# A graph network of four layers on one core: the one-hot matrices of four tiles built by one tensor-tensor compare

### What is the reference?

```python
h = jnp.maximum(_layernorm(x), 0.0)
# L0: sum
agg = segment_sum(h[src] + (edge_attr_64 @ We_w + We_b), dst, N);  x = x + relu(((1+eps)*h + agg) @ W1 + b1) @ W2 + b2
# L1: sum of relu messages
m = relu(concat([h[dst], h[src], edge_attr_16]) @ W_m1 + b_m1) @ W_m2 + b_m2;  agg = segment_sum(m, dst, N)
# L2: maximum
out = segment_max(h_theta[src] + (h_phi - h_theta)[dst], dst, N)
# L3: three times
h = relu(h @ w_self + (segment_sum(h[src], dst, N) / deg) @ w_neigh + b)
```

### What does the change do?

`dve_s` builds four matrices by one tensor-tensor compare, with `iota` repeated along the tiles and the four columns of receivers repeated along the 128 positions, both by stride 0. The semaphore rises by four at its end. In `sum_pass` VectorE now does four adds and then one such compare; in `lagging_adds` the order of the work is as it was.

```diff
+        iota4 = w("iota").rearrange("p (t w) -> p t w", t=1).to_broadcast([P, 4, P])
+
         def dve_s(dve, ps, i, column, js):
-            for j in js:
-                dve.tensor_scalar(out=S[:, j % U, :], in0=w("iota"), scalar1=column[:, bass.ds(i * U + j, 1)],
-                                  scalar2=None, op0=ALU.is_equal).then_inc(ps.s_ready, 1)
+            for j in js[::4]:
+                ends = column[:, bass.ds(i * U + j, 4)].rearrange("p (t o) -> p t o", o=1).to_broadcast([P, 4, P])
+                dve.tensor_tensor(out=S[:, j % U:j % U + 4, :], in0=iota4, in1=ends, op=ALU.is_equal
+                                  ).then_inc(ps.s_ready, 4)
...
                 with dve.Fori(0, NIT) as i:
                     b = dve_bases(bass.ds(i * U, U))
-                    for j in range(U):
-                        dve_add(dve, ps, b, i, [j])
-                        dve_s(dve, ps, i, rel, [j + HALF])
+                    for g in range(4):
+                        dve_add(dve, ps, b, i, range(4 * g, 4 * g + 4))
+                        dve_s(dve, ps, i, rel, range(4 * g + HALF, 4 * g + HALF + 4))
```

### What does the profiler show before the change?

The page is one execution under the profiler, slowest core; times in us unless marked ns, Lnnn a source line. Parts: engine busy times, 40 slices in busy tenths (PEclk is TensorE's granted clock), DMA queues, the critical chain, the costliest instruction groups (busy, mean ns, idle before and its releaser), DMA issues. The chain is left out here.

```text
span 13718.7 us, 227939 instructions
## 1 busy us (share of the span) xinstructions
PE 9444.9 (69%) x42998; PEld 6141.6 (45%) x42999; DVE 6109.8 (45%) x22046; ACT 1500.8 (11%) x3204; POOL 9647.0 (70%) x10092
## 2 busy tenths in 40 slices
PE   6888888888888877777765555556666665555554
PEld 5666665666666544455442222224444444222222
DVE  4333333455555456666653333334333333333333
ACT  1000002333333310000010000001000001000000
POOL 6777773777777357777747777776777775777776
PEclk5555555677777655555555555555555556555555
DMA  3333331222222112212111111112222221111111
GB/s 103 86 85 86 86 85 35 51 50 50 50 50 50 27 33 40 40 40 40 40 30 26 26 26 26 26 25 58 53 53 53 53 53 34 26 26 26 26 26 32
DMA packets 628317, 627.94 MB, mean 46 GB/s; under 512 B 359362, under 2 KB 368322, under 8 KB 628035
## 3 DMA queue, kind: packets, MB, share of 16 engines
q0 software_dynamic: 319488, 382.32, 14.8%
q1 hardware_dynamic: 308802, 245.33, 6.2%
HBM read 541.11 MB, written 80.64 MB: 45 GB/s over the span
## 5 line engine op out<-in xcount | busy, mean ns | idle before, releaser
L172 POOL DMA_INDIRECT arena<-table,idxw x9984 | 9529.3, 954 | 3287.2 <-issue 2740.6
L1007 PE MATMUL PS<-arena 128*64 128x128 f32 (+3 forms) x28300 | 6349.9, 390 | 3684.9 <-DVE agg L215 1358.5
L1007 PEld LDWEIGHTS PS<-arena 128*64 128x64 f32 (+3 forms) x28300 | 4001.3, 203 | 5840.7 <-issue 3408.7
L215 DVE TENSOR_TENSOR agg<-PS,agg 64x128 f32 (+2 forms) x9984 | 2856.7, 286 | 5623.7 <-PE PS L1007 5208.9
L206 DVE TENSOR_SCALAR arena<-W,rel 128x128 f32<-128x128 f32 x8360 | 2230.0, 281 | 9.7 <-ACTq L136 9.3
L1007 PE MATMUL PS<-W,arena 17*128 17x64 f32 (+6 forms) x5092 | 1074.3, 396 | 96.6 <-ACT arena L541 53.7
L1007 PEld LDWEIGHTS PS<-W,arena 17*128 17x128 f32 (+3 forms) x5092 | 1020.6, 303 | 185.3 <-issue 113.5
L603 ACT ACTIVATE arena<-PS 128x320 bf16<-128x320 f32 x1672 | 731.5, 437 | 1336.9 <-PE PS L1103 1327.4
L926 DVE TENSOR_TENSOR_SCAN arena<-arena,PS 64x512 f32<-64x512 bf16 x416 | 529.0, 1272 | 584.4 <-PE PS L1190 582.6
L541 ACT ACTIVATE arena<-agg 64x896 f32 (+5 forms) x70 | 65.9, 941 | 6383.1 <-PEq L275 4221.7
L1007 PE MATMUL PS<-ident_b,big 128*128 128x128 bf16 (+1 forms) x3344 | 681.6, 238 | 41.8 <-ACT arena L603 34.7
(11 more groups left out here) (98 smaller groups left out, 1961.8 us busy)
## 6 DMA issues: line engine op xcount, KB each, us to landing
arena<-table,idxw POOLq DMA_INDIRECT x9984, 2.5
arena<-ea_in SPq DMA_DIRECT2D x208, 256.0 KB, 3.0
edge_term<-arena SPq DMA_DIRECT2D x208, 256.0 KB, 2.1
arena<-edge_term SPq DMA_DIRECT2D x208, 256.0 KB
arena<-scan_mask SPq DMA_DIRECT2D x208, 128.0 KB, 3.0
idxw<-src_idx SPq DMA_DIRECT2D x1248, 4.0 KB, 1.7
arena<-ef_in SPq DMA_DIRECT2D x208, 64.0 KB
table<-arena SPq DMA_DIRECT2D x56, 224.0 KB, 1.9
```

What stands on the lines that cost most here:

```text
L172: pool.indirect_dma_start(out=ps.msg[:, j, :], out_offset=None, in_=table[ps.k], in_offset=bass.IndirectOffsetOnAxis(ap=idxw[:, j:j + 1], ...
L215: dve.tensor_tensor(out=win, in0=acc_slot(j, ps.rows), in1=win, op=ALU.add).then_inc(ps.added, 1)
L1007: return pe.matmul(out_, lhsT, rhs, start=start, stop=stop)
```

### What were the times without the change?

| what | value |
|---|---|
| median of three runs | 13,721.99 us |
| the profiled execution's own time | 13,720.5 us |
| its span in the profile | 13,718.7 us |
| mean granted clock of TensorE | 0.553 of full speed |
| busy: TensorE matmul / weight load | 9,444.9 us (69%) / 6,141.6 us (45%) |
| busy: VectorE | 6,109.8 us (45%) |
| busy: ScalarE | 1,500.8 us (11%) |
| busy: GpSimd | 9,647.0 us (70%) |

### What did the forecast say?

The prediction took GpSimd's serial gathers to bound the six edge passes. Longer holds in 3a and 3c, the maximum pass, first pass and 3b, less the second pass's gain, summed to about +270 us: 13,990 us, range 13,690 to 14,240 us.

### What happened to the run time?

Change in run time: +2.3%.

The changed kernel took 14,029.38 us (median of four runs, 14,005.69 to 14,053.58 us); the kernel before, measured beside it, 13,716.62 us (13,709.24 to 13,734.01 us). The ratio is 1.0226, with a 95% interval of 1.0201 to 1.0252: slower by 2.3%. The profiled execution's own time was 14,049.97 us, its span 14,048.2 us, with a mean granted clock of 0.551 of full speed (0.553 before).

What follows compares the result with a forecast made beforehand.

Steps and rivals of the forecast that it cites:

- GpSimd's own pace bounds the passes (12.45 of 13.72 ms), and VectorE's saving reaches nearly nothing: Six edge passes: 9984 serial gathers set the time; VectorE's some 0.4 us saved per four tiles hardly reaches the end.
- One compare of 512 columns takes 0.69 us: VectorE, per four tiles: one compare replaces four of 281 ns, its 0.69 us extended from 256 and 448 columns.
- A gather that starts under it is held until it ends, less 0.12 us, here for about 0.45 us: At gather starts: GpSimd waits for the running VectorE operation, about 0.45 us per four tiles; short ones cost up to 0.1 each.
- 3a and 3c together +175 us: Passes 3a and 3c: holds of 0.30 us per group of four against 0.09 before, +0.21 us over 832 groups.
- The first pass +62 us: First edge pass: longer holds of gathers cost +0.15 us per group of four tiles, +62 us.
- The maximum pass +58 us: Third edge pass: longer holds of gathers cost +0.14 us per group of four tiles, +58 us.
- The holds before the change: Gather delays already in the old kernel: 75 us in 3a and 3c, about 25 us in the maximum pass.
- 3b +21 us: Pass 3b: longer holds of gathers cost +0.05 us per group of four tiles, +21 us.
- The second pass gives back 42 us: Second edge pass: the shorter VectorE chain saves 0.1 us per group of four tiles, -42 us.
- The sum +270 us, 13,990 us: Whole kernel: the gains and losses of the six edge passes together add about +270 us, giving 13,990 us.
- The way to the other side: the rarer compare misses the gathers' starts: Edge passes: today's holds vanish, the second pass gains 40 us, time 13,580 us; chance of faster by over 0.2%: 0.17.

Runs made afterwards that it cites:

- the later compare: The changed kernel with two small PSUM copies between the four adds and the compare in the first pass, 3a, 3b and 3c: 14,061.65 us.

### Why was the prediction right?

**The main cause.** GpSimd sets the pace of the edge passes, and the compare of 0.68 us with both operands in SBUF lengthens gathers, above all those that start while it runs. This made the mean gather 994 ns instead of 954, 394 us in all, and the span grew by 330 us. It is shown by the run that had the change as it stands but read the row of 0 to 127 from PSUM in four of the six passes: their gathers went back to 943 to 946 ns (3a from 1723.3 to 1569.9 us), and the kernel took 13,719.85 us instead of 14,029.38, with the compare as long and as close to the gathers' starts.

The maximum pass kept the compare in that run. There the cause is shown by the run with four single-source compares in place of the wide one: its gathers took 1581.6 us, against 1669.2 us with the wide compare and 1582.1 us before, in an order of work that is the same in all three. But only 61 gathers (23 us) started while the compare ran; 270 gathers (75 us) had started 0.54 to 1.04 us before it, while the operation in front of it, a scan of 1.27 us, ran. How the compare lengthens those is open.

The Trainium skill, page "SBUF — State Buffer", section "SBUF: two separate sides", says that VectorE and GpSimd share one pair of SBUF ports under an exclusive lock, taken by a VectorE operation in a two-port mode or with two SBUF inputs, the latter only against a GpSimd operation that reads SBUF. The gather's indices (`idxw`) lie in SBUF. By that rule the compare with one operand in PSUM leaves the pair to GpSimd, and the run with the row in PSUM agrees (943 to 946 ns a gather). The page also says that whichever starts first keeps the pair for its whole instruction; a gather that started first did not keep it here, since a compare that started 0.04 us behind a gather of 0.94 us ran its usual 0.68 us and did not wait for it, and the measurement decides.

Point by point:

- *GpSimd's own pace bounds the passes (12.45 of 13.72 ms), and VectorE's saving reaches nearly nothing.* Right. The gather of 0.94 us and the 0.30 us behind it give 12.38 ms as rounded; six passes of 2075.8 us, the length of one without a hold, give 12.45 ms. VectorE was busy for 38% to 62% of the five stretches of the kernel before, so that idle half of each pass, as the prediction has it, is a rough mean. Its busy time fell by 440 us, and no pass but the second was shorter after the change, that one by 4.7 us; in five passes the length changed by what the gathers' busy time changed. Four single-source compares in the new order, without the wide compare, took 13,669.12 us, 0.23% faster than before.
- *One compare of 512 columns takes 0.69 us.* Right: 0.681 and 0.657 us.
- *A gather that starts under it is held until it ends, less 0.12 us, here for about 0.45 us.* Right in 3a, where compares that started up to 0.2 us ahead of a gather lengthened it by 0.39 to 0.53 us and the gather ended 0.82 us after them (0.94 less 0.12). The sum took 0.30 us for each of the 416 groups; 300 gathers took over 1.0 us in 3a, and 228 in 3c.
- *3a and 3c together +175 us.* Measured +112.5 and +74.7, together +187.2 us.
- *The first pass +62 us.* Measured +79.3.
- *The maximum pass +58 us.* Measured +87.1, and the way it comes about was only in part foreseen: gathers that wait for the compare that runs at their start make up 23 us, and 75 us are in gathers that had started 0.54 to 1.04 us before it, during the scan. The holds before the change were also put too high there, at about 25 us; the gathers exceeded 1570 us by 12 us.
- *3b +21 us.* This step failed: 0.0 us. The compares there come mostly 0.1 to 0.3 us behind a gather's start, and no gather was held.
- *The second pass gives back 42 us.* This step failed too: -4.7 us. It left out that the wide compare holds gathers in this pass as well: they took 40.5 us more, and GpSimd's idle time in front of them fell by 45.1 us (its waits for VectorE's operation of 425 ns on the gathered rows from 121.7 to 69.6 us). This pass was furthest from its term, by 37 us. With the same instructions its length was 2173.0 us in the changed kernel, at a granted clock of 0.71, and 2121.7 and 2125.5 us, both at 0.74, in the two runs that changed only other passes (the row in PSUM, the later compare), so that no gain or loss of 50 us there should be put down to the change.
- *The sum +270 us, 13,990 us.* The medians give +313 us, the spans +330 us. The terms add up to +274 us and the passes to +348.9 us, and the stages between them, which have no term, were 19 us shorter. 3b erred to the one side and the other passes to the other, so that the total is as close owes something to luck.
- *The way to the other side: the rarer compare misses the gathers' starts.* The compares missed the gathers' starts in 3b and in no other pass. The holds of before did vanish in the four passes that read the row from PSUM: their gathers took 83 us less than before the change. But the second and third passes, which kept the compare, took 124 us more there, and the kernel was no faster than before to within its interval (ratio 0.9986, 0.9964 to 1.0008). No run had the row in PSUM in all six passes.

### What carries over to other kernels?

Where GpSimd issues indirect DMAs back to back and sets the pace, judge a VectorE operation by how long it keeps two SBUF operands busy and by whether a gather can start under it, not by the VectorE time that it saves: here one of 0.68 us cost up to 0.59 us of GpSimd in pass 3a, while four of 0.21 us in a row cost at most 0.15 us there. Moving one operand to PSUM took the conflict away at the same duration, and breaking a long operation into short ones helps only if a look at the gathers' durations shows that GpSimd gets in between. A small delay that was to move the operation off the gathers' starts was no cure: two short copies in front of it took 64 and 31 us off the gathers of two passes and put 85 us on those of a third, and the kernel took 14,061.65 us.

### What did the runs show of the hardware that was not expected?

- The same VectorE operation costs by when it falls: 3a lost 112.5 us to it and 3b, with gathers twice as wide, none; in 3a it started up to 0.2 us ahead of a gather 225 times, in 3b never.
- Two compares of 256 columns in a row let a gather in between them in the first pass (1.04 us) but not in 3a (1.57 us).
- A compare directly behind two short copies holds gathers that start up to 0.14 us before its recorded start (1.64 us instead of 0.94), and behind a scan of 1.27 us it lengthens gathers that started up to 1.04 us before it; what VectorE takes in advance there was not isolated.
- Single-source compares of 128 columns hold a gather too (1.04 us instead of 0.94 in 3a of the kernel before, with 327 gathers over 1.0 us in that pass); with a second tensor operand and the same 0.28 us 475 gathers took over 1.0 us, and the kernel lost 0.42%.
